# Attention scores in blocks of 32 keys on 32x32 tiles, with attention times v placed later on PE

**Trace summary.** One profiled execution on the slowest core, in us unless ns is written; L12 is line 12 of the kernel. 1 busy time (PEld: TensorE's weight loads), 2 busy tenths in 40 slices (PEclk: granted clock), 3 DMA queues, 4 the chain that ended last, 5 costly groups with the idle time before them and its releaser, 6 DMA issues.

```text
span 229.5 us, 8484 instructions
## 1 busy us (share of the span) xinstructions
PE 214.7 (94%) x3032; PEld 149.4 (65%) x3036; DVE 182.3 (79%) x546; ACT 190.4 (83%) x1069; POOL 121.8 (53%) x259
## 2 busy tenths in 40 slices
PE   7999989899999999999999999999999998889984
PEld 3356556567667676667667676667667676657973
DVE  5598967666879887988879987988878887767775
ACT  3198999989898989989898989999898989999630
POOL 4574372568434764658634764668534344545510
PEclk9999999999999999999999999999999999999999
DMA  5991100010001000010001000110001000000012
GB/s 170 316 368 65 49 4 0 4 49 0 3 6 46 26 26 1 26 46 16 17 0 49 26 26 1 27 46 22 8 1 49 27 24 3 26 0 27 0 26 69
DMA packets 8665, 9.71 MB, mean 42 GB/s; under 512 B 944, under 2 KB 6448, under 8 KB 8496
## 3 DMA queue, kind: packets, MB, share of 16 engines
q1 hardware_dynamic: 8480, 8.98, 12.2%
q10 hardware_dynamic: 144, 0.20, 0.3%
HBM read 5.11 MB, written 2.10 MB: 31 GB/s over the span
## 4 chain that ended last, share of the span: by engine, by line
PE 57%; ACT 31%; issue 6%; DVE 3%; DMA 1%; SPq 0%; DVEq 0%
ACT probs L352 30%; PE s_ps L597 13%; PE f_ps L642 12%; PE a_ps L612 10%; PE s_ps L589 6%; PE n_ps L655 3%; PE m_ps L559 3%; PE n_ps L630 2%; DMA ctx_all<-in_ctxT 1%; DVE count L915 1%; PE n_ps L739 1%; PE s_ps L663 1%; PE a_ps L621 1%; PE f_ps L545 1%; PE s_ps L762 1%
## 5 line engine op out<-in xcount | busy, mean ns | idle before, releaser
L352 ACT ACTIVATE probs<-s_ps,neg_max 128x128 f32<-128x128 f32 (+1 forms) x512 | 165.6, 386 | 1.2 <-DVE neg_max L863 1.0
L352 ACT ACTIVATION_READ_ACCUMULATOR probs<-s_ps,neg_max 128x1 f32 x512 | 129.1, 253 | 0.0
L861 DVE TENSOR_REDUCE neg_max<-s_ps 128x4 f32<-128x512 f32 x64 | 44.3, 691 | 29.6 <-PE s_ps L597 29.4
L597 PE MATMUL s_ps<-q_apart,k_all 32*64 32x256 f32 (+1 forms) x1024 | 56.3, 334 | 0.0
L597 PEld LDWEIGHTS s_ps<-q_apart,k_all 32*64 32x64 f32 x1024 | 32.6, 131 | 21.9 <-issue 13.7
L476 POOL TENSOR_TENSOR inv_sum<-inv_row,head_here 128x32 f32<-128x32 f32 x32 | 7.7, 241 | 73.2 <-DVE inv_row L870 73.2
L589 PE MATMUL s_ps<-tri,ident_bf 128*128 128x256 bf16 x128 | 24.9, 277 | 8.0 <-ACT probs L352 7.2
L360 ACT ACTIVATE relu<-f_ps 128x512 f32<-128x512 f32 x28 | 16.9, 602 | 17.9 <-PE f_ps L642 17.9
L642 PE MATMUL f_ps<-x_t,wfc_c 128*128 128x256 f32 x112 | 30.2, 392 | 0.0
L655 PE MATMUL n_ps<-late_sb,hidden 128*128 128x128 f32 x208 | 30.1, 288 | 0.0
L612 PE MATMUL a_ps<-probs,v_pad 128*32 128x64 f32 (+1 forms) x1024 | 27.8, 249 | 0.5 <-DVE x_all L879 0.5
(11 more groups left out here) (139 smaller groups left out, 265.5 us busy)
## 6 DMA issues: line engine op xcount, KB each, us to landing
out<-x_all SPq DMA_DIRECT2D x15, 128.0 KB, 1.8
q_apart<-q_full SPq DMA_DIRECT2D x28, 64.0 KB, 1.9
ctx_all<-in_ctxT SPq DMA_DIRECT2D x1, 1536.0 KB, 13.9
late_sb<-in_w_late SPq DMA_DIRECT2D x1, 576.0 KB, 6.4
ctx_all<-in_ctxT SPq DMA_DIRECT2D x2, 256.0 KB, 4.3
x_all<-in_x SPq DMA_DIRECT2D x1, 256.0 KB, 5.3
qkv_sb<-in_w_qkv ACTq DMA_DIRECT2D x1, 193.0 KB, 2.9
x_all<-in_x SPq DMA_DIRECT2D x1, 192.0 KB, 4.0
```

The source lines that it names most:

```text
L352: e = act.activation(probs[s % 2][:, start:start + w], src, ACT.Exp, bias=neg_max[:, s % 2, c:c + 1], accum_out=row_sum[:, s % 2, c:c + 1])
L597: m = pe.matmul(dst[:, 2:4, 0:HALF] if high else dst[:, 0:2, :], keys, q_apart[rows, g % QRING, j:SHARE:2, at + high * HALF:at + T], start ...
L861: dve.tensor_reduce(neg_max[:, s % 2, p * 4:p * 4 + 4].rearrange("p (b j) -> p b j", b=UNIT), blocks[:, :, 0:2, :], AX_X, ALU.max, negate= ...
```

**Starting point.**

| what | value |
|---|---|
| device time, median of 3 runs | 233.61 us (231.14 to 235.27) |
| the profiled execution's own time / its span | 231.61 / 229.5 us |
| PE busy, matmuls | 214.7 us (94%), 3032 |
| PE weight loads busy | 149.4 us (65%), 3036 |
| VectorE (DVE) busy | 182.3 us (79%) |
| ScalarE (ACT) busy | 190.4 us (83%) |
| GpSimd (POOL) busy | 121.8 us (53%) |
| chain that ended last, by engine | PE 57%, ACT 31%, issue 6%, DVE 3% |
| granted TensorE clock | 0.999 of full speed |

**Task.**

```python
qh, kh, vh = proj(layernorm(x), Wq, bq), proj(ctx, Wk, bk), proj(ctx, Wv, bv)   # [B, 16, 128, 8]
z = einsum('bhqd,bhkd->bhqk', qh, kh) / sqrt(8)
z = where(tril(ones(T, T)), z, -inf)
attn = softmax(z, axis=-2)                      # over q
out = einsum('bhqk,bhkd->bhqd', attn, vh)
x = x + tanh(g_xattn) * (out @ Wc.T + bc)
h = square(relu(layernorm(x) @ W_fc.T)); y = h @ W_proj.T
# 5 steps of a leaky integrate-and-fire unit on y give a spike count
x = x + tanh(g_ffn) * spike_count(y) / 5
```

**Modification.** Keys are cut into four blocks of 32, and a block t needs only the queries from 32t on (128, 96, 64 or 32 of them). A score product now has 32 rows (4 heads times 8 dimensions) and 32 keys, and four heads share the 128 partitions; the mask is added by products of 32 rows and 32 columns. Exponentials, sums and v are laid out to match, VectorE takes four maxima per unit in place of two, v is projected in pieces of 32 keys by 32 columns, GpSimd weighs v in one instruction that also writes the zeros, and attention times v is one product per block and group. The rows of `wc` are loaded by eight transfers. On PE, attention times v comes behind the turn of x2 and the expansion.

```diff
-HALF = T // 2
-PAIRS = H // 2
-VP = 32
+KEYS = 32
+BLOCKS = T // KEYS
+WIDTHS = [T - KEYS * t for t in range(BLOCKS)]
+PROBS_AT = [GROUPS * sum(WIDTHS[:t]) for t in range(BLOCKS)]
+PROBS = GROUPS * sum(WIDTHS)
...
         (SyncE)
-            sp.dma_start(late_sb[:], w_late).then_inc(late_loaded, 16)
+            n = 2 * ND
+            for h in range(H // 2):
+                at = (h % TILES * 2 + h // TILES) * n
+                sp.dma_start(wc[h * n:(h + 1) * n, :], w_late[at:at + n, 0:D]).then_inc(late_loaded, 16)
+            sp.dma_start(late_sb[:, D:], w_late[:, D:]).then_inc(late_loaded, 16)
...
         (ScalarE, exps)
-                for high in range(2):
+                for t in range(BLOCKS):
                     for b in range(UNIT):
-                        for i in range(2):
-                            r = (p * UNIT + b) * 2 + i
-                            c = high * PAIRS + r
-                            w = HALF if high else T
-                            start = PAIRS * T + r * HALF if high else r * T
-                            src = scores_of(p)[:, b, high * 2 * T + i * T:high * 2 * T + i * T + w]
-                            e = act.activation(probs[s % 2][:, start:start + w], src, ACT.Exp,
-                                               bias=neg_max[:, s % 2, c:c + 1], accum_out=row_sum[:, s % 2, c:c + 1])
+                        r = p * UNIT + b
+                        c = t * GROUPS + r
+                        first = PROBS_AT[t] + r * WIDTHS[t]
+                        e = act.activation(probs[s % 2][:, first:first + WIDTHS[t]],
+                                           scores_of(p)[:, b, t * T:t * T + WIDTHS[t]], ACT.Exp,
+                                           bias=neg_max[:, s % 2, t, r:r + 1], accum_out=row_sum[:, s % 2, c:c + 1])
...
         (GpSimd, weigh_v)
-                for high in range(2):
-                    dst = v_pad[s % 2][:, high * PAIRS * VP:(high + 1) * PAIRS * VP]\
-                        .rearrange("p (r c) -> p r c", c=VP)[:, :, VP // 2:].rearrange("p r (a d) -> p r a d", a=2)
-                    m = pool.tensor_tensor(dst, v_all[:, s, :].rearrange("p (r a d) -> p r a d", a=2, d=ND),
-                                           inv_sum[:, high, :, :].unsqueeze(3).to_broadcast([T, PAIRS, 2, ND]), ALU.mult)
-                m.then_inc(v_pad_ready, 1)
+                pool.tensor_tensor(v_pad[s % 2][:].rearrange("p r (j d) -> p r j d", d=ND),
+                                   v_all[:, s, :].rearrange("p (r d) -> p r d", d=ND).unsqueeze(2)
+                                   .to_broadcast([T, BLOCKS * GROUPS, SHARE, ND]),
+                                   inv_sum[:].unsqueeze(3).to_broadcast([T, BLOCKS * GROUPS, SHARE, ND]), ALU.mult)\
+                    .then_inc(v_pad_ready, 1)
...
         (PE, project_v)
-                    for half in range(2):
-                        for head, rows in ((0, half), (1, 1 - half)):
-                            dst = ps[rows * HALF:(rows + 1) * HALF, i * D:(i + 1) * D]
-                            m = pe.matmul(dst.rearrange("p (r a d) -> p r a d", a=2, d=ND)[:, :, head, :],
-                                          ctx_all[:, at + half * HALF:at + (half + 1) * HALF],
-                                          wv.rearrange("k (r a d) -> k r a d", a=2, d=ND)[:, :, head, :],
+                    for t in range(BLOCKS):
+                        for j in range(SHARE):
+                            m = pe.matmul(ps[j * KEYS:(j + 1) * KEYS, i * D + t * KEYS:i * D + (t + 1) * KEYS],
+                                          ctx_all[:, at + t * KEYS:at + (t + 1) * KEYS],
+                                          wv.rearrange("k (g j d) -> k g j d", j=SHARE, d=ND)[:, :, j, :],
                                           start=True, stop=True)
...
         (PE, scores)
-                for b in range(UNIT):
-                    diag = scores_of(p)[:, b, :].rearrange("p (j q) -> p j q", q=T)[:, :, 0:HALF]
-                    pe.matmul(diag, ident_bf[:], tri[:], start=True, stop=False, skip_group_check=True)
-                for high in range(2):
+                for j in range(SHARE):
                     for b in range(UNIT):
                         rows = slice((p * UNIT + b) * ROWS, (p * UNIT + b + 1) * ROWS)
-                        keys = k_all[rows, s * T + high * HALF:s * T + (high + 1) * HALF]
-                        for place in range(2):
-                            j = 1 - place if high else place
-                            dst = scores_of(p)[place * HALF:(place + 1) * HALF, b, :].rearrange("p (j q) -> p j q", q=T)
-                            m = pe.matmul(dst[:, 2:4, 0:HALF] if high else dst[:, 0:2, :], keys,
-                                          q_apart[rows, g % QRING, j:SHARE:2, at + high * HALF:at + T],
+                        dst = scores_of(p)[j * KEYS:(j + 1) * KEYS, b, :].rearrange("p (t q) -> p t q", q=T)
+                        pe.matmul(dst[:, :, 0:KEYS], ident_bf[rows, rows], tri[rows, :, :], start=True, stop=False,
+                                  skip_group_check=True)
+                for t in range(BLOCKS):
+                    for j in range(SHARE):
+                        for b in range(UNIT):
+                            rows = slice((p * UNIT + b) * ROWS, (p * UNIT + b + 1) * ROWS)
+                            m = pe.matmul(scores_of(p)[j * KEYS:(j + 1) * KEYS, b, t * T:t * T + WIDTHS[t]],
+                                          k_all[rows, s * T + t * KEYS:s * T + (t + 1) * KEYS],
+                                          q_apart[rows, g % QRING, j, at + t * KEYS:at + T],
                                           start=False, stop=True, skip_group_check=True)
...
         (PE, attend)
-                for high in range(2):
-                    for place in range(2):
-                        for tile in range(TILES):
-                            r = place * TILES + tile
-                            at = (high * PAIRS + r) * VP + (0 if place else VP // 2)
-                            start, w = (PAIRS * T + r * HALF, HALF) if high else (r * T, T)
-                            m = pe.matmul(o_ps[32 * tile:32 * tile + 32, high * HALF:], v_pad[s % 2][:, at:at + 32],
-                                          probs[s % 2][:, start:start + w], start=(not high and place == 0),
-                                          stop=(high == 1 and place == 1))
+                for t in range(BLOCKS):
+                    for r in range(GROUPS):
+                        first = PROBS_AT[t] + r * WIDTHS[t]
+                        m = pe.matmul(o_ps[r * ROWS:(r + 1) * ROWS, t * KEYS:], v_pad[s % 2][:, t * GROUPS + r, :],
+                                      probs[s % 2][:, first:first + WIDTHS[t]], start=(t == 0), stop=(t == BLOCKS - 1),
+                                      skip_group_check=True)
...
         (PE, the steps)
                 scores(2 * s + 2)
-                if s >= 1:
-                    attend(s - 1)
...
                     turn_x2((s - 3) // 2)
                 if s >= 4:
                     expand((s - 4) // 2, s % 2)
+                if s >= 1:
+                    attend(s - 1)
                 fill(s)
                 scores(2 * s + 3)
...
         (VectorE, maxes)
-                blocks = scores_of(p).rearrange("p b (j q) -> p b j q", q=T)
-                dve.tensor_reduce(neg_max[:, s % 2, p * 4:p * 4 + 4].rearrange("p (b j) -> p b j", b=UNIT),
-                                  blocks[:, :, 0:2, :], AX_X, ALU.max, negate=True)
-                dve.tensor_reduce(neg_max[:, s % 2, PAIRS + p * 4:PAIRS + p * 4 + 4].rearrange("p (b j) -> p b j", b=UNIT),
-                                  blocks[:, :, 2:4, 0:HALF], AX_X, ALU.max, negate=True).then_inc(max_ready, 1)
+                for t in range(BLOCKS):
+                    m = dve.tensor_reduce(neg_max[:, s % 2, t, p * UNIT:(p + 1) * UNIT],
+                                          scores_of(p)[:, :, t * T:t * T + WIDTHS[t]], AX_X, ALU.max, negate=True)
+                m.then_inc(max_ready, 1)
```

More of the change, by code:

```diff
@@ L103, in gated_block_kernel @@
         centre = sb("centre", [128, 128])
-        tri = sb("tri", [T, 4 * HALF], BF16)
-        head_here = sb("head_here", [T, 2, 2])
+        tri = sb("tri", [T, BLOCKS, KEYS], BF16)
+        head_here = sb("head_here", [T, SHARE])
+        bv_here = sb("bv_here", [T, GROUPS * ND])
         minus_half = sb("minus_half", [128, PG])
@@ L128, in gated_block_kernel @@
         q_apart = sb("q_apart", [D, QRING, SHARE, PG * T])
[L131 to L136, removed]
+        neg_max = sb("neg_max", [T, 2, BLOCKS, GROUPS])
+        row_sum = sb("row_sum", [T, 2, BLOCKS * GROUPS])
+        inv_row = sb("inv_row", [T, BLOCKS * GROUPS])
+        inv_sum = sb("inv_sum", [T, BLOCKS * GROUPS, SHARE])
+        probs = [sb(f"probs{i}", [T, PROBS]) for i in range(2)]
+        v_pad = [sb(f"v_pad{i}", [T, BLOCKS * GROUPS, SHARE * ND]) for i in range(2)]
         attn_t = sb("attn_t", [D, T])
```

(36 more changed lines are left out.)

**Estimate beforehand.** The prediction took a chain of PE and ScalarE in turns to set 6.5 us a sequence, then VectorE and PE together about 6.1; 0.4 us times 31 is 12 us less, giving 222 us, range 208 to 244.

**Outcome.** New time over old: 1.097, so slower.

The changed kernel takes 254.43 us (median of 5 runs, 253.22 to 258.81) against 231.46 us before (median of 5; the 233.61 us given with the profile before is the median of the first three): a ratio of 1.097, 95% interval 1.088 to 1.106. It is slower by about a tenth, outside the forecast range of 208 to 244 us.

A forecast was written before the change was run, and what follows sets the result against it.

The forecast's parts named there:

- The strongest way to the other side: PE's scores: 64 passes a unit cost 20 ns or more each, scores 1.3 us or more, kernel 250 us; slower by over 2%: 0.22.
- PE's own sum: PE's total busy time, 29.36 of 30 us before; in the slower case it passes 7 us a sequence.
- Mask and scores at 0.9 us in place of 1.20: PE's chain: columns a tile fall from 384 to 320 and set the time, not the count of passes.
- Attention times v off the chain: PE's order: moving attention times v behind the expansion takes its 0.80 us off the chain closing each sequence.
- VectorE's price: Maxima: four for two, 1.24 us for 1.10, twice a sequence, lifting VectorE's sum from 5.6 to about 5.9 us a sequence.
- 6.1 us a sequence: Steady part: each sequence takes about 6.1 us in place of 6.5, bound by VectorE and PE together.

**Why the prediction was wrong.**

**The main cause: PE's instructions did not come fast enough behind the v products.** The forecast was 222 us and the kernel took 254.43 us. With the projection of v put back to 16 products for four sequences, and all else of the change kept (v's rows then stand in the wrong order, so this measures time alone), it took 232.18 us; with 96 products of zeros set before each of these projections, so that the number of PE's instructions was again that of the changed kernel, it took 254.50 us. So the loss of some 22 us is caused by 192 more instructions per four sequences in one place, not by what they compute. Pauses of PE at the boundaries of blocks of 256 instructions, past the first 30 us, add up to 19.4 us in the changed kernel, 19.8 us with the zeros and 5.6 us with the old v products; the zeros' own time on PE, some 6.9 us, is the other part of the loss in their kernel. The trace of the changed kernel shows how: PE stood for 1.5 to 2.8 us (from the start of one instruction to that of the next) at instructions 3,772, 5,564, 7,356, 9,148, 10,940 and 12,732, all 188 above a multiple of 256, and each time went on 1.2 to 1.6 us after a 16 KB transfer on the instruction queue had ended. The Trainium skill, in "Runtime: NRT & Kernel Launch", section "Instruction fetch mechanics", says that instructions are refilled in blocks of 16 KiB, 256 instructions, and that the cost of crossing a block is mostly hidden. The trace agrees on the block and not on the cost: here the crossing cost up to 2.81 us.

**The step that failed: the v products were no term of the sum.** The forecast took PE's cost to be its time on products, counted the passes of the scores, and left out the projection of v, whose passes go from 32 to 128 for four sequences; the arrival of PE's instructions was in no term. As time on PE the v products were a small thing, 1.22 us in place of 1.08. As instructions they are a block of 256 in about 1.2 us, where the next block was there 2.6 to 4.1 us after the one before had been entered. Every fourth sequence shows it: from sequence 15 to 16 the exponentials of the changed kernel ended 8.68 us apart, with the old v products 6.34.

**The strongest way to the other side named the count of passes, but the wrong passes and the wrong price; that its 250 us came near is luck.** It said that 64 passes of a unit's scores might cost 20 ns or more each to issue and lift PE's own sum. But PE's busy time fell, from 29.36 to 26.4 us of 30, and the scores took 0.85 us and not 1.3. A pass with its load took 13 ns in the scores (64 in 0.85 us), 9.5 ns in the v products (128 in 1.22) and 9.0 ns with zeros (96 in 0.86). The Trainium skill, in "TensorEngine Tiling (Array Packing)", section "Instruction Overhead", gives each matmul about 60 cycles of overhead; at the granted 2.4 GHz that would be an estimated 25 ns, and in the trace passes on several tiles follow each other in about half of it or less.

**Mask and scores at 0.9 us in place of 1.20: the size was right, its reason holds only in part.** The chain has 0.92 us. The reason given was that the columns of a tile set the time and the count does not. In the v products that nearly holds: with the same columns on each tile, 32 passes took 1.08 us and 128 took 1.22. In the kernel before with its score products cut into four, each four in a row on one tile, it does not: again with the same columns, 64 passes took 2.51 us where 16 took 0.81. With scores in bf16, half the passes, and so half the columns in all, took 0.35 us in place of 0.85; that fits a price per pass as well as one per column.

**Attention times v off the chain, for a gain of its 0.80 us: wrong.** The order moved alone, in the kernel before, cost 2% (236.05 us, ratio 1.020, interval 1.009 to 1.031). In VectorE's program the copy of the attention result still stood ahead of the copy of the turned x2; VectorE waited 19.7 us in all for the later products, and PE waited 5.7 and 2.9 us for VectorE in turn. That this place in VectorE's order is the cause was read from these waits and not tried. In the kernel with blocks of 32 keys and the old v products the order made no difference that can be measured: 233.48 us with the old one, 232.18 with the new.

**VectorE's price and 6.1 us a sequence: nearly right, where the supply did not bind.** The four maxima took 1.23 us, 1.24 had been estimated. With the old v products a sequence took 6.22 us, against 6.44 before, a gain of 0.2 where 0.4 was forecast. It still did not show in the total: with the old v products the exponentials of sequence 7 ended at 62.0 us, before at 58.8, so the start took back 3.2 us of the 4.3 that sequences 11 to 31 win. Why the start is dearer stays open; the step from the first sequence to the second alone took 10.5 us in place of 6.3. In the changed kernel they ended at 68.2 us.

**The clock was a companion, not the main cause.** In the changed kernel's profiled execution the granted clock was at 1.2 GHz for 31 us from 11 us on, and fell to it again for 10 us from about the pause that ended at 69.85 us and for 7 us after the one that ended at 101.61 us. But from 120 us on it was 2.4 GHz throughout, and the pauses at the block boundaries and the 7.9 to 9.3 us of every fourth sequence went on. And at nearly the same mean granted clock the gap stays: the changed kernel took 254.09 us at 0.959 where the one with the old v products took 235.10 at 0.962, and the kernel with zeros took 250.15 us at 0.978 where it took 230.27 at the same. That is 19 to 20 us of the 22; what is left may be the clock's.

**What to carry to other kernels.**

When a change cuts products into smaller tiles, count PE's instructions per stretch of time and not only its columns: every product in fp32 is two passes and two loads, and here PE stood where it ran through 256 instructions before the next ones had come, 2.6 to 4.3 us (median 3.7) after the last block was entered, however little time each product took. Look for it as "issue" in the middle of a run of equal products, at instruction numbers with one remainder modulo 256. And when work is moved on one engine, look at where its consumer stands in the other engines' programs: here the wait only changed its place. Whether moving the consumer along would have helped was not tried.

**What the runs showed of the hardware that was not expected.**

- PE's instructions came in blocks of 256 (57 transfers of 16 KB for 14,626 instructions, 24 for 6,179), one block ahead at a time; at the 17 pauses of over 0.4 us at block boundaries past the first 30 us, a block had lasted 2.64 to 4.26 us, median 3.7, some 14 ns an instruction.
- 1,536 instructions in eight places made the loss: a kernel with 13,095 instructions of PE took 232.18 us, and one with 14,631, where the 1,536 more stand there, 254.50. How much of it is the burst and how much the sum was not told apart. With scores in bf16 the burst stood in a kernel of 10,535 instructions, and six pauses at block boundaries past the first 30 us, 10.1 us in all, remained. Four sequences of the changed kernel are 1,813 instructions, which at 3.7 us a block would by estimate need 26 us even if they were spread evenly; with the old v products four sequences took 24.9 us, in the changed kernel 28.0. Nor did a run move the boundary: in the kernels with the long pauses it fell close behind the v products or within them.
- Passes spread over several tiles took 9 to 13 ns each; 64 passes that reload the weights of the same 32x64 tiles, four products in a row, took 2.51 us, 39 ns each. With its score, v and attention products cut so, the kernel before took 450.05 us, at a mean granted clock of 0.765 to 0.827.
